# Second-pass scores of a rotary attention in a ring of four PSUM banks shared with the transposes, max parts on GpSimd

## The chip, the cores and the metric

One core of one Trainium2 chip. The metric is the device time of one execution in microseconds (us). The kernel before takes 1924.06 us, the median of 3 runs.

## The reference

A stack of four blocks, all float32, on x of shape (4, 1024, 128): rotary attention, FFN, attention with a position bias, FFN, each with a layer norm before it and a residual after it. Only the first is touched:

```python
q, k, v = split(layernorm(x) @ Wqkv)          # 16 heads of 8
q, k = rope(q), rope(k)
att = softmax(causal(q @ k.T * 8 ** -0.5))    # (4, 16, 1024, 1024)
x = x + (att @ v) @ Wo + bo
```

## The kernel before

Five engines run their own programs side by side, ordered by semaphores. The rotary attention (`rope_attention`) handles 16 **units** of four heads (4 batches x 16 heads / 4). A unit has two passes over the scores.

- **First pass** (`scores1`, L739, with a mask matmul L737 on diagonal tiles): TensorE computes the scores with queries on the partitions, 36 tiles of up to 128x512 a unit, in a ring of three PSUM banks (3 to 5). VectorE reduces each tile to row maxima (`banks`, L669). At the end it joins them (L674) and splits the negated maximum into three bf16 parts (`split_max`, L680 to L686). TensorE transposes the parts into bank 7 (`max_transposed`, L781), ScalarE copies them to SBUF (`max_row`, L646), and SP writes them with two DMAs (L533) into rows of the stacked queries, so that the second pass subtracts the maximum within its matmul.
- **Second pass** (`scores2`, L749): scores with keys on the partitions, 12 steps of four heads, each head one tile of up to 128x512, in a ring of three PSUM banks (0 to 2). ScalarE takes the exponential of each tile into `probs` (L626). GpSimd zeroes the causal triangle in the diagonal steps 0 to 3 and 8 to 11 (L572). TensorE multiplies with the values (`weighted`, L765, "the product") one step later, into bank 6. Steps 0, 4 to 8 have 512 columns; 1 and 9 have 384, 2 and 10 have 256, 3 and 11 have 128.
- **Outputs.** After step 3 and step 11 ScalarE copies bank 6 (`o_evac`, L615), TensorE transposes it into bank 7 (`o_transposed`, L774, at the end of steps 1 and 5), ScalarE copies that back (`o_back`, L609), VectorE takes the reciprocal of the sums (L690) and GpSimd normalises (L586).

The order on TensorE is written by hand. A step is the list below; a "place" holds the first-pass tiles of the next unit (steps 0 to 6) or of the one after it (steps 7 to 11), given by a table of weights (`PLACES`). Tiles 0 to 7 (the diagonal ones) stand in steps 7 and 8, tiles 8 to 14 in steps 9 to 11, tiles 15 to 35 in steps 0 to 6.

```python
IN_A_STEP = (0, "place", 1, "place", 2, "place", 3, "place", "product")
```

The bank of a tile is fixed by its number, and TensorE waits for the reader of the bank's last content:

```python
psS[n % RING]                                                    # second pass, RING = 3
pe.wait_ge(exp_done, u * (G4 * STEPS) + (n + 1 - RING))          # scores2
pe.wait_ge(p1_max, u * TILES + (n + 1 - RING))                   # scores1
```

A unit's second pass also waits at its start until its max rows have landed (`m_loaded`). TensorE's units 1 to 12 are a loop of three units a turn; the other engines' units, and TensorE's units 0 and 13 to 15, are written out. In unit 14 there is no first-pass work from step 7 on, in unit 15 none at all; pieces of the next block stand there in its place.

Of the kernel before, what the change touches and what calls it, by code (L numbers as in the profile page):

```python
# [20 lines left out]
P = 128  # L21
B, T, D = 4, 1024, 128
NT = B * T // P
CH = 512
# [435 lines left out]
assert TILES % RING == 0 and STEPS * G4 % RING == 0  # L460
# [28 lines left out]

def rope_attention(nc, g, block, f):  # L490
# [4 lines left out]
    with ExitStack() as c:  # L495
        sb = lambda name, shape, dt=F32: c.enter_context(nc.sbuf_tensor(name, shape, dt))
        sem = lambda name: g.ctx.enter_context(nc.semaphore(name))
        stack, vu, mx, m_all, mneg, mrest, mrow, oT, o_raw, rden = (
            g.stack, g.vu, g.mx, g.m_all, g.mneg, g.mrest, g.mrow, g.oT, g.o_raw, g.rden)
# [4 lines left out]
        joined, mneg1, mrest1, mneg2, mneg3, m_T, m_row, m_loaded = (  # L504
            sem("max_joined"), sem("mneg1"), sem("mrest1"), sem("mneg2"), sem("mneg3"), sem("m_T"), sem("m_row"), sem("m_loaded"))
# [58 lines left out]
        def _(pool):  # L564
            def zero_above(u, first, last=False):

                for n, s in enumerate(DIAG_STEPS):
# [20 lines left out]

            zero_above(0, True)
# [8 lines left out]
        def _(act):  # L598
# [6 lines left out]
            def o_back(n):  # L605
                act.wait_ge(o_T, n + 1)
                if not (isinstance(n, int) and n == 0):
                    act.wait_ge(o_norm, n)
                act.copy(o_raw[:, :, :, :], psX.rearrange("p (t j w) -> p t j w", t=TPC, j=G4)[:, :, :, 0:VW]).then_inc(o_in, 1)  # L609
# [7 lines left out]
            def half(u, i, first, ahead):  # L617
# [3 lines left out]
                for s, (qc, kt, off) in enumerate(SECOND_PASS):  # L621
                    for h in range(G4):
# [3 lines left out]
                        act.activation(pt[s % 3][:, h, off:CH], psS[(G4 * s + h) % RING][:, off:CH], ACT.Exp,  # L626
# [3 lines left out]
                    if s == 2 and not first:  # L630
                        o_back(u * 2 - 1)
                    if s == TPC + 2:
                        o_back(u * 2)
                    if s == TPC:
                        o_evac(u * 2, u * STEPS + TPC)
                    if ahead and s == MAX_T:
                        max_row(u + 1)
# [24 lines left out]
        def _(dve):  # L662
# [9 lines left out]
            def split_max(u):  # L672
# [3 lines left out]
                m = m_all[:, :].rearrange("x (p n) -> x p n", p=2)  # L676
                rest = mrest[:, :].rearrange("x (p n) -> x p n", p=2)
                if not (isinstance(u, int) and u == 0):
                    dve.wait_ge(m_T, u)
                dve.tensor_scalar(mneg[:, :, 0, :], m, -1.0, None, ALU.mult).then_inc(mneg1, 1)  # L680
                dve.wait_ge(mneg1, u + 1)
                dve.scalar_tensor_tensor(rest, m, -1.0, mneg[:, :, 0, :], ALU.mult, ALU.subtract).then_inc(mrest1, 1)
                dve.wait_ge(mrest1, u + 1)
                dve.tensor_copy(mneg[:, :, 1, :], rest).then_inc(mneg2, 1)
                dve.wait_ge(mneg2, u + 1)
                dve.tensor_tensor(mneg[:, :, 2, :], rest, mneg[:, :, 1, :], ALU.subtract).then_inc(mneg3, 1)  # L686
# [5 lines left out]
            def half(u, first, ahead=True, after=True):  # L692
                for s in range(STEPS):
                    if ahead and s == LATER:
                        split_max(u + 1)
# [18 lines left out]
            split_max(0)  # L714
# [10 lines left out]
        def _(pe):  # L725
# [18 lines left out]
            def scores2(u, i, s, h, first):  # L744
                qc, kt, off = SECOND_PASS[s]
                n = G4 * s + h
                if not (first and n < RING):
                    pe.wait_ge(exp_done, u * (G4 * STEPS) + (n + 1 - RING))
                pe.matmul(psS[n % RING][:, off:CH], k_side(i, h)[:, kt * P:(kt + 1) * P], q_side(i, h)[:, qc * CH + off:(qc + 1) * CH],  # L749
# [19 lines left out]
            def o_transposed(n, others):  # L769

                pe.wait_ge(o_out, n + 1)
                others()
                for t in range(TPC):
                    ins = pe.transpose(psX[:, t * P:(t + 1) * P], oT[:, t * P:(t + 1) * P], g.identf[:, :])  # L774
                ins.then_inc(o_T, 1)

            def max_transposed(u):
                pe.wait_ge(mneg3, u + 1)
                if not (isinstance(u, int) and u == 0):
                    pe.wait_ge(o_in, 2 * u - 1)  # L780
                pe.transpose(psX[0:3 * G4 * NQ, 0:P // 2].bitcast(BF16), mneg[:, :, :, :].rearrange("x p s n -> x (p s n)"), g.identb[:, :]).then_inc(m_T, 1)  # L781

            def half(u, i, first, ahead=True, after=True, filled=0):
                pe.wait_ge(m_loaded, 32 * (u + 1))
                for s in range(STEPS):
                    place = 0
                    for what in IN_A_STEP:
                        if isinstance(what, int):
                            scores2(u, i, s, what, first)
# [12 lines left out]
                    if s == 1 and not first:  # L802
                        o_transposed(u * 2 - 1, lambda: pe.wait_ge(m_row, u + 1))
                    if s == TPC + 1:
                        o_transposed(u * 2, (lambda: pe.wait_ge(m_row, u + 1)) if first else (lambda: pe.wait_ge(o_in, u * 2)))
# [27 lines left out]
            with pe.Fori(0, (UNITS - 4) // 3) as v:  # L833
                for k in range(3):
# [930 lines left out]
```

## Time and profile before

| what | us |
|---|---|
| median of 3 runs (1919.92 to 1930.53) | 1924.06 |
| the profiled execution's own time | 1917.62 |
| its span in the trace | 1915.9 |
| TensorE busy | 1809.5 |
| VectorE busy | 1346.6 |
| ScalarE busy | 1156.0 |
| GpSimd busy | 598.3 |
| second-pass scores, first to last start | 117.0 to 591.0 |

Busy times overlap, since the engines run side by side. The rotary attention takes about a quarter of the span. In the views by time, the number at a row's start is the time in us from the start of the span and the second one how long the instruction or the merged run of instructions lasts; what stands in brackets is the idle time of the engine before it and who ended it. A matmul's end is modelled, so successive matmuls overlap in the rows.

### The profile page before, as it was taken

What the parts mean: (1) busy time and instruction counts of PE and PEld (TensorE: products, weight loads), DVE (VectorE), ACT (ScalarE), POOL (GpSimd) and SP (SyncE); (2) the same over time, 40 slices, a digit from 0 to 9 for tenths busy, and PEclk for the clock granted to TensorE, in tenths of its full rate; (3) what the DMA queues carried; (4) which work ended last, traced back from release to release, by engine and by line L of the source; (5) the groups of instructions that cost most, each with busy time, mean ns of one, the idle gap of its engine ahead of it and who ended that gap; (6) DMA issues with size and microseconds to landing.
All of it is one profiled execution on the core that took longest, in us unless ns stands there. A gap on an engine that the chain in (4) does not pass through costs nothing. (4 is left out here: it accounts for less than half of the span.)

```text
span 1915.9 us, 42527 instructions
## 1 busy us (share of the span) xinstructions
PE 1809.5 (94%) x13817; PEld 1012.4 (53%) x13817; DVE 1346.6 (70%) x4161; ACT 1156.0 (60%) x2671; POOL 598.3 (31%) x891
## 2 busy tenths in 40 slices
PE   6799999999988889999999999999999999999988
PEld 3323333333323446666666666666666666666643
DVE  7788888888844766666767676667666666666755
ACT  5347777777775346666666565666666666666522
POOL 7502222122232223333333333333333333333311
PEclk9779999999999999999999999999999999999999
DMA  4401011110100110101001001001010010010011
GB/s 121 151 2 44 25 41 35 30 43 23 43 25 23 39 60 25 43 22 37 29 22 44 22 22 44 22 31 35 22 39 28 22 44 22 24 43 22 30 39 39
DMA packets 61848, 70.91 MB, mean 37 GB/s; under 512 B 8098, under 2 KB 50882, under 8 KB 61734
## 3 DMA queue, kind: packets, MB, share of 16 engines
q1 hardware_dynamic: 61318, 68.49, 11.5%
q10 hardware_dynamic: 416, 1.25, 0.2%
q14 instruction: 84, 0.69, 0.1%
q8 instruction: 30, 0.49, 0.1%
HBM read 36.84 MB, written 11.56 MB: 25 GB/s over the span
## 5 line engine op out<-in xcount | busy, mean ns | idle before, releaser
L1416 POOL TENSOR_SCALAR room<-room,b_rden 128x768 f32<-128x768 f32 (+7 forms) x512 | 375.1, 745 | 747.2 <-DVE b_rden L1504 743.7
L1496 DVE CUSTOM_DVE_ANT_0 room<-ps,band 128x768 f32<-128x768 f32 (+7 forms) x512 | 386.9, 756 | 186.5 <-PE ps L1606 132.5
L1448 ACT ACTIVATE room<-room,b_neg_max 128x768 f32<-128x768 f32 (+7 forms) x512 | 398.6, 779 | 67.5 <-DVE b_neg_max L1500 62.5
L669 DVE TENSOR_REDUCE row_max<-ps 128x1 f32<-128x512 f32 (+4 forms) x768 | 375.4, 550 | 81.9 <-PE ps L739 80.9
L626 ACT ACTIVATE probs<-ps 128x512 f32<-128x512 f32 (+3 forms) x768 | 328.7, 505 | 116.0 <-PE ps L749 108.0
L1459 ACT COPY probsT<-ps 128x512 f32<-128x512 f32 (+3 forms) x384 | 203.6, 530 | 277.2 <-PE ps L1617 277.1
L1617 PEld LDWEIGHTS ps<-identf,room 128*128 128x128 f32 x2304 | 262.3, 141 | 198.1 <-issue 118.4
L1617 PE MATMUL ps<-identf,room 128*128 128x128 f32 x2304 | 351.3, 279 | 2.6 <-ACT probsT L1459 2.0
L1606 PE MATMUL ps<-pair_qk 64*128 64x512 f32 (+3 forms) x1536 | 319.1, 520 | 4.5 <-DVE b_max L1496 4.4
L749 PE MATMUL ps<-stack 64*128 64x512 bf16 (+3 forms) x768 | 209.7, 332 | 36.3 <-ACT probs L626 28.5
L572 POOL TENSOR_SCALAR_AFFINE_SELECT probs<-probs 128x256 f32<-128x256 f32 x256 | 103.6, 406 | 388.2 <-ACT probs L626 383.2
L739 PE MATMUL ps<-stack 64*128 64x128 bf16 (+3 forms) x1152 | 206.1, 286 | 1.7 <-DVE row_max L669 0.7
L1514 DVE COPY probsT<-ps 128x512 f32<-128x512 f32 (+3 forms) x384 | 188.1, 490 | 16.6 <-PE ps L1617 16.3
L1606 PEld LDWEIGHTS ps<-pair_qk 64*128 64x128 f32 x1536 | 127.3, 186 | 112.2 <-issue 92.9
L749 PEld LDWEIGHTS ps<-stack 64*128 64x128 bf16 x768 | 59.9, 93 | 195.0 <-ACT probs L626 174.6
L765 PE MATMUL ps<-probs,v_unit 128*9 128x512 f32 (+3 forms) x1536 | 160.7, 490 | 0.4 <-POOL probs L572 0.4
L1630 PE MATMUL ps<-probsT,room 128*64 128x128 f32 x2304 | 154.4, 279 | 0.0
L1630 PE MATMUL ps<-probsT,pair_v 128*64 128x128 f32 x2304 | 154.0, 278 | 0.0
L1521 DVE COPY room<-ps 128x128 f32<-128x128 f32 x256 | 73.3, 286 | 100.3 <-PE ps L1630 100.3
L1582 PE MATMUL ps<-x_normT,w_pair 128*128 (+1 forms) x256 | 137.1, 619 | 0.0
L1630 PEld LDWEIGHTS ps<-probsT,room 128*64 128x64 f32 x2304 | 123.4, 137 | 25.5 <-issue 23.7
L1630 PEld LDWEIGHTS ps<-probsT,pair_v 128*64 128x64 f32 x2304 | 123.1, 136 | 25.8 <-issue 23.3
(175 smaller groups left out, 1737.0 us busy)
## 6 DMA issues: line engine op xcount, KB each, us to landing
batch_xT<-x_normT SPq DMA_DIRECT2D x33, 512.0 KB, 3.0
band<-bias_rows_dram SPq DMA_DIRECT2D x64, 128.0 KB, 2.1
stack<-qk_parts_dram SPq DMA_DIRECT2D x64, 96.0 KB
qk_parts_dram<-room SPq DMA_DIRECT2D x6, 768.0 KB, 5.3
stack<-qk_parts_dram SPq DMA_DIRECT2D x64, 64.0 KB
bias_rows_dram<-bias_rows_once_dram SPq DMA_DIRECT2D x16, 192.0 KB, 3.7
w_pair<-L_attn_b_Wq SPq DMA_DIRECT2D x33, 64.0 KB, 1.9
w_pair<-L_attn_b_Wk SPq DMA_DIRECT2D x33, 64.0 KB, 1.9
```

Of the source, the lines that this page charges most:

```text
L626: act.activation(pt[s % 3][:, h, off:CH], psS[(G4 * s + h) % RING][:, off:CH], ACT.Exp, scale=float(HD_A) ** -0.5).then_inc(exp_done, 1)
L669: ins = dve.reduce_max(mx[:, kind, (h % 2) * 2 + h // 2, qt:qt + tiles], src, AX.X)
L739: ins = pe.matmul(ps1[n % RING][:, col * P:(col + w) * P], q_side(i, h)[:, qt * P:(qt + 1) * P], k_side(i, h)[:, k0 * P:(k0 + w) * P], sta ...
L749: pe.matmul(psS[n % RING][:, off:CH], k_side(i, h)[:, kt * P:(kt + 1) * P], q_side(i, h)[:, qc * CH + off:(qc + 1) * CH], start=True, stop ...
L1416: pool.tensor_scalar(p, p, rden[:, t % SLOTS, h:h + 1], 1.0, ALU.mult, ALU.mult).then_inc(norm_done, 1)
L1448: act.activation(p, p, ACT.Exp, bias=mneg[:, t % SLOTS, h:h + 1], scale=1.0 / HD_B, accum_out=den[:, t % SLOTS, h:h + 1]).then_inc(exp_don ...
L1459: act.copy(pT[t % 2][:, h, q * GROUP:q * GROUP + nb, :].rearrange("p n q -> p (n q)"), psT[(g0 + q) % 2][:, 0:nb * P]).then_inc(t_out[mine ...
L1496: dve.tensor_tensor_reduce(out=sc[:, slot, h, 0:w], in0=psS[h][:, 0:w], in1=band[par][:, h, T - w:T], scale=1.0, scalar=LOW, op0=ALU.add, ...
L1514: dve.tensor_copy(pT[t % 2][:, h, q * GROUP:q * GROUP + nb, :].rearrange("p n q -> p (n q)"), psT[(g0 + q) % 2][:, 0:nb * P]).then_inc(t_o ...
L1606: ins = pe.matmul(psS[h][:, lo:hi], qk[par][rows, 0, qt * P:(qt + 1) * P], qk[par][rows, 1, lo:hi], start=True, stop=True)
L1617: ins = pe.transpose(psT[n % 2][:, (b % GROUP) * P:(b % GROUP + 1) * P], sc[:, t % SLOTS, h, b * P:(b + 1) * P], g.identf[:, :])
L1630: ins = pe.matmul(psO[h * HD_B:(h + 1) * HD_B, at:at + P], v[par][:, b, h * HD_B:(h + 1) * HD_B], pT[t % 2][:, h, b, :], start=b == 0, sto ...
```

## The change

1. **Second ring.** The second-pass scores, the transposes of the outputs and the transpose of the max parts now share one ring of four banks (7, 0, 1, 2). `second_ring` lists all their uses in TensorE's order; an item takes the bank of the item four places ahead of it in this list and waits for that one's reader (`ring_free`).
2. **ScalarE's copies.** `o_back` moves from behind the exponentials of steps 2 and 6 to ahead of them; `max_row` keeps its place in ScalarE's order (behind the exponentials of step 8).
3. **Max parts.** VectorE only joins the maxima; GpSimd splits the maximum (not negated) into its parts, behind the zeroing of step 3 and the normalising that follows it. ScalarE's copy of the transposed parts multiplies by -1.
4. **TensorE's loop** over units 1 to 12 is written out.

```diff
-psS = [bank(n) for n in range(RING)]
-psX = bank(7)
+psS = [bank(7), bank(0), bank(1), bank(2)]
+def ring(kind, n):
+    return psS[PLACE_2[kind, n] % RING_2]
...
+def second_ring():
+    order = [("max", 0)]
+    for u in range(UNITS):
+        for s in range(STEPS):
+            order += [("scores", u * (G4 * STEPS) + G4 * s + h) for h in range(G4)]
+            if s == 1 and u > 0:
+                order.append(("out", 2 * u - 1))
+            if s == TPC + 1:
+                order.append(("out", 2 * u))
+            if s == MAX_T and u + 1 < UNITS:
+                order.append(("max", u + 1))
+    return order
...
+def ring_free(kind, n):
+    at = PLACE_2[kind, n] - RING_2
+    if at < 0:
+        return
+    kind, n = ORDER_2[at]
+    if kind == "scores":
+        pe.wait_ge(exp_done, n + 1)
+    elif kind == "out":
+        pe.wait_ge(o_in, n + 1)
+    else:
+        pe.wait_ge(m_row, n + 1)
...
 # GpSimd, zero_above
+                    if n == 3 and not last:
+                        split_max(u + 1)
+            def split_max(u):
+                wait_alone(pool, joined, u + 1, g.seen_pool)
+                m = m_all[:, :].rearrange("x (p n) -> x p n", p=2)
+                rest = mrest[:, :].rearrange("x (p n) -> x p n", p=2)
+                if u > 0:
+                    pool.wait_ge(m_T, u)
+                pool.tensor_copy(mmax[:, :, 0, :], m).then_inc(mmax1, 1)
+                pool.wait_ge(mmax1, u + 1)
+                pool.tensor_tensor(rest, m, mmax[:, :, 0, :], ALU.subtract).then_inc(mrest1, 1)
+                pool.wait_ge(mrest1, u + 1)
+                pool.tensor_copy(mmax[:, :, 1, :], rest).then_inc(mmax2, 1)
+                pool.wait_ge(mmax2, u + 1)
+                pool.tensor_tensor(mmax[:, :, 2, :], rest, mmax[:, :, 1, :], ALU.subtract).then_inc(mmax3, 1)
...
 # ScalarE, half
                 for s, (qc, kt, off) in enumerate(SECOND_PASS):
+                    if s == 2 and not first:
+                        o_back(u * 2 - 1)
+                    if s == TPC + 2:
+                        o_back(u * 2)
+                    if ahead and s == MAX_T + 1:
+                        max_row(u + 1)
                     for h in range(G4):
...
-                act.copy(mrow[:, :], psX[0:3 * G4 * NQ, 0:P // 2].bitcast(BF16)).then_inc(m_row, 1)
+                act.mul(mrow[:, :], ring("max", u)[0:3 * G4 * NQ, 0:P // 2].bitcast(BF16), -1.0).then_inc(m_row, 1)
...
 # VectorE, split_max becomes join_max: the four instructions behind the join go
+                if u > 0:
+                    dve.wait_ge(mmax3, u)
                 dve.reduce_max(m_all[:, :], mx[:, :, :, :].rearrange("p k h q -> p (h q) k"), AX.X).then_inc(joined, 1)
...
 # TensorE
-            with pe.Fori(0, (UNITS - 4) // 3) as v:
-                for k in range(3):
-                    half(v * 3 + (k + 1), (k + 1) % 3, False, filled=v + ((k + 3) // 3 + 1))
+            for u in range(1, UNITS - 3):
+                half(u, u % 3, False, filled=(u + 2) // 3 + 1)
```

The first place is ScalarE's program around steps 1 to 3 of unit 1. `oT` (L615, L656 in the changed file) is the copy of bank 6, `o_raw` (L609, L650) the copy of the transposes, `probs` (L626, L673) the exponentials of a step. Before:

```order
L626 ACTIVATE probs0<-ps 128x512 [waits s2_done] x3
L615 COPY oT<-ps 128x512 [waits o_T,pv_done]
L626 ACTIVATE probs1<-ps 128x384 [waits pv_done,s2_done]
L626 ACTIVATE probs1<-ps 128x384 [waits s2_done] x3
L626 ACTIVATE probs2<-ps 128x256 [waits pv_done,s2_done]
L626 ACTIVATE probs2<-ps 128x256 [waits s2_done] x3
L609 COPY o_raw<-ps 128x144 [waits o_norm,o_T]
L626 ACTIVATE probs0<-ps 128x128 [waits pv_done,s2_done]
```

And in the changed kernel:

```order
L673 ACTIVATE probs0<-ps 128x512 [waits s2_done] x3
L656 COPY oT<-ps 128x512 [waits o_T,pv_done]
L673 ACTIVATE probs1<-ps 128x384 [waits pv_done,s2_done]
L673 ACTIVATE probs1<-ps 128x384 [waits s2_done] x3
L650 COPY o_raw<-ps 128x144 [waits o_norm,o_T]
L673 ACTIVATE probs2<-ps 128x256 [waits pv_done,s2_done]
L673 ACTIVATE probs2<-ps 128x256 [waits s2_done] x3
L673 ACTIVATE probs0<-ps 128x128 [waits pv_done,s2_done]
```

The copy of the transposes has moved ahead of the four exponentials of step 2 (and in the same way ahead of those of step 6).

The second place is GpSimd's program of one unit in the changed kernel, from the zeroing of step 3 to that of step 9 (L595 zeroes, L626 normalises, L613 to L619 split the maximum):

```order
L595 AFFINE_SELECT probs0<-probs0 128x2x128 [waits exp_done] x2
L626 TENSOR_TENSOR room<-o_raw,rden 128x4x32 [waits o_rden]
L613 CAST max_parts<-row_max_joined 128x2x16 [waits max_joined,m_T]
L615 TENSOR_TENSOR max_rest<-row_max_joined,max_parts 128x32 [waits mmax1]
L617 CAST max_parts<-max_rest 128x2x16 [waits mrest1]
L619 TENSOR_TENSOR max_parts<-max_rest,max_parts 128x2x16 [waits mmax2]
L595 AFFINE_SELECT probs2<-probs2 128x2x128 [waits exp_done] x2
L595 AFFINE_SELECT probs0<-probs0 128x2x128 [waits exp_done] x2
```

The four instructions that split the maximum are new there; before, the zeroing of step 8 followed directly on the normalising.

## Rows read from the trace of the kernel before

**Rows 1.** The page, its busy line and the group of L749.
```profile
PE 1809.5 (94%) x13817; PEld 1012.4 (53%) x13817; DVE 1346.6 (70%) x4161; ACT 1156.0 (60%) x2671; POOL 598.3 (31%) x891
L749 PE MATMUL ps<-stack 64*128 64x512 bf16 (+3 forms) x768 | 209.7, 332 | 36.3 <-ACT probs L626 28.5
```
**Rows 2.** ScalarE in order of time, units 6, 7, 13 and 14.
```profile
321.88 0.26 ACT L646 COPY max_rows<-ps 96x128 bf16<-96x128 bf16 x1 [1.19 <-PE ps L781]
...
332.93 1.21 ACT L626 ACTIVATE probs<-ps 128x256 f32<-128x256 f32 x4 [1.08 <-PE ps L749]
334.00 0.31 ACT L609 COPY o_raw<-ps 128x144 f32<-128x144 f32 x1
...
351.82 0.26 ACT L646 COPY max_rows<-ps 96x128 bf16<-96x128 bf16 x1 [1.18 <-PE ps L781]
...
531.35 0.26 ACT L646 COPY max_rows<-ps 96x128 bf16<-96x128 bf16 x1 [1.19 <-PE ps L781]
...
553.43 2.06 ACT L626 ACTIVATE probs<-ps 128x512 f32<-128x512 f32 x4
555.80 2.06 ACT L626 ACTIVATE probs<-ps 128x512 f32<-128x512 f32 x4 [0.31 <-PE ps L749]
```
**Rows 3.** Busy us: span; PE, PEld, DVE, ACT, POOL; clock; DMA share, GB/s.
```profile
311.40:341.35 29.95, 28.00 (x234) 9.71 (x234) 24.66 (x55) 22.18 (x54) 7.22 (x18) 1.00 0.13 35
322.36:331.81 9.45, 8.39 (x79) 2.95 (x78) 8.92 (x25) 7.87 (x22) 4.00 (x10) 1.00 0.15 38
343.72:351.70 7.98, 7.98 (x69) 3.07 (x65) 6.23 (x14) 5.07 (x10) 0.81 (x2) 1.00 0.00 1
```
**Rows 4.** TensorE in order of time, from step 8 of unit 6 to step 6 of unit 7.
```profile
321.58 0.26 PE L781 MATMUL ps<-identb,neg_max_parts 128*96 128x128 bf16 x1
...
330.06 0.38 PE L739 MATMUL ps<-stack 64*128 64x512 bf16 x1
330.76 0.33 PE L749 MATMUL ps<-stack 64*128 64x384 bf16 x1 [0.32 <-ACT probs L626]
331.05 1.05 PE L765 MATMUL ps<-probs,v_unit 128*9 128x512 f32 x8
332.03 0.66 PE L774 MATMUL ps<-identf,oT 128*128 128x128 f32 x4
...
332.85 0.38 PE L749 MATMUL ps<-stack 64*128 64x256 bf16 x2
333.37 0.28 PE L749 MATMUL ps<-stack 64*128 64x256 bf16 x1 [0.15 <-ACT probs L626]
...
334.56 0.28 PE L749 MATMUL ps<-stack 64*128 64x128 bf16 x3
...
335.16 0.23 PE L749 MATMUL ps<-stack 64*128 64x128 bf16 x1
...
339.47 0.38 PE L739 MATMUL ps<-stack 64*128 64x512 bf16 x1
...
341.58 0.59 PE L749 MATMUL ps<-stack 64*128 64x512 bf16 x2
...
342.43 0.39 PE L749 MATMUL ps<-stack 64*128 64x512 bf16 x1 [0.25 <-ACT probs L626]
```
**Rows 5.** VectorE in order of time: the join, step 2, steps 4 and 5.
```profile
313.79 0.26 DVE L674 TENSOR_REDUCE row_max_joined<-row_max 128x32 f32<-128x96 f32 x1
...
333.05 1.89 DVE L669 TENSOR_REDUCE row_max<-ps 128x1 f32<-128x512 f32 x3 [1.23 <-PE ps L739]
...
336.32 4.88 DVE L669 TENSOR_REDUCE row_max<-ps 128x1 f32<-128x512 f32 x8 [0.53 <-PE ps L739]
```
**Rows 6.** GpSimd: two groups by shape (busy, mean ns), and one zeroing.
```profile
L219 POOL TENSOR_TENSOR room<-qk_rest,room 128x1024 bf16<-128x1024 f32 x6 | 12.8, 2143 | 4.4 <-ACT room L302 4.4
L207 POOL TENSOR_TENSOR minus_mean_rstd<-minus_mean_and_var_eps,rstd 128x8 f32<-128x8 f32 x3 | 0.6, 202 | 0.2
...
330.00 0.41 POOL L572 TENSOR_SCALAR_AFFINE_SELECT probs<-probs 128x256 f32<-128x256 f32 x1 [0.57 <-ACT probs L626]
```
**Rows 7.** The window behind the two DMAs of the max rows, columns as in rows 3.
```profile
325.00:326.50 1.50, 1.35 (x16) 0.43 (x16) 1.19 (x4) 1.03 (x6) 0.81 (x2) 1.00 0.00 0
```

More of the change, by code:

```diff
@@ L459 @@
 RING = 3
-assert TILES % RING == 0 and STEPS * G4 % RING == 0
+RING_2 = 4
+assert TILES % RING == 0
 IN_A_STEP = (0, "place", 1, "place", 2, "place", 3, "place", "product")
@@ L608, in o_back @@
                     act.wait_ge(o_norm, n)
-                act.copy(o_raw[:, :, :, :], psX.rearrange("p (t j w) -> p t j w", t=TPC, j=G4)[:, :, :, 0:VW]).then_inc(o_in, 1)
+                act.copy(o_raw[:, :, :, :], (ring("out", n) if n < 2 * UNITS - 1 else psS[0]).rearrange("p (t j w) -> p t j w", t=TPC, j=G4)[:, :, :, 0:VW]).then_inc(o_in, 1)
             def o_evac(n, pv):
@@ L742, in scores1, with scores2 @@
                     ins.then_inc(p1_done, 1)
-            def scores2(u, i, s, h, first):
+            def ring_free(kind, n):
[9 more added lines that the diff above has]
+                    pe.wait_ge(m_row, n + 1)
+            def scores2(u, i, s, h):
                 qc, kt, off = SECOND_PASS[s]
[L746 to L749, printed above, removed]
+                n = u * (G4 * STEPS) + G4 * s + h
+                ring_free("scores", n)
+                pe.matmul(ring("scores", n)[:, off:CH], k_side(i, h)[:, kt * P:(kt + 1) * P], q_side(i, h)[:, qc * CH + off:(qc + 1) * CH],
                           start=True, stop=True).then_inc(s2_done, 1)
@@ L767, in weighted, with o_transposed @@
                 ins.then_inc(pv_done, 1)
-            def o_transposed(n, others):
+            def o_transposed(n, dst):
                 pe.wait_ge(o_out, n + 1)
-                others()
                 for t in range(TPC):
-                    ins = pe.transpose(psX[:, t * P:(t + 1) * P], oT[:, t * P:(t + 1) * P], g.identf[:, :])
+                    ins = pe.transpose(dst[:, t * P:(t + 1) * P], oT[:, t * P:(t + 1) * P], g.identf[:, :])
                 ins.then_inc(o_T, 1)
             def max_transposed(u):
[L778 to L781, printed above, removed]
+                pe.wait_ge(mmax3, u + 1)
+                ring_free("max", u)
+                pe.transpose(ring("max", u)[0:3 * G4 * NQ, 0:P // 2].bitcast(BF16), mmax[:, :, :, :].rearrange("x p s n -> x (p s n)"), g.identb[:, :]).then_inc(m_T, 1)
             def half(u, i, first, ahead=True, after=True, filled=0):
@@ L788, in half @@
                         if isinstance(what, int):
-                            scores2(u, i, s, what, first)
+                            scores2(u, i, s, what)
                         elif what == "product" and s > 0:
@@ L802, in half @@
                     if s == 1 and not first:
-                        o_transposed(u * 2 - 1, lambda: pe.wait_ge(m_row, u + 1))
+                        ring_free("out", u * 2 - 1)
+                        o_transposed(u * 2 - 1, ring("out", u * 2 - 1))
                     if s == TPC + 1:
-                        o_transposed(u * 2, (lambda: pe.wait_ge(m_row, u + 1)) if first else (lambda: pe.wait_ge(o_in, u * 2)))
+                        ring_free("out", u * 2)
+                        o_transposed(u * 2, ring("out", u * 2))
                     if ahead and s == MAX_T:
```

42 lines of the change are left out of this document (15 added, 27 removed).

## The prediction

> **What bounds the kernel now.** I read the page first, then one unit of the rotary attention cut out by windows, then the order in time of each engine inside that unit. The page [rows 1] shows TensorE busy 94% of the span and, for the second-pass scores (L749, 768 of them), waits on the exponential (L626). One unit of the attention lasts 29.92 us: ScalarE copies the max rows at 321.88 in one unit and at 531.35 seven units later [rows 2], so 209.47 / 7. In that time [rows 3] VectorE is busy 24.66 us, ScalarE 22.18 and GpSimd 7.22; no vector engine is full. TensorE shows 28.00 us of busy time, but it also shows waits, and these must be measured from start to start. In step 6 the scores of heads 1 and 2 start 0.22 us apart (the row at 341.58 holds both), head 3 should follow 0.22 after head 2, at 342.02, and starts at 342.43 [rows 4]: 0.41 us lost, of which the row shows 0.25 as idle. The reason is the ring of three banks: head 3 reuses the bank of head 0 of the same step, whose exponential must end first, and behind head 3 stand the product and the whole next step.
>
> So TensorE's program order is the bound, stretched by short waits: on ScalarE through the ring of score banks, and on VectorE through the other ring of three, that of the first-pass tiles. Steps 7 and 8 (the mask tiles) have no wait: TensorE is busy 7.98 of 7.98 us there [rows 3]. Nothing can be gained in them.
>
> **The change, part by part.** Step numbers are those of the second pass, 12 in a unit; "product" is L765; gains are per unit.
>
> *Step 8 end to the product in step 1.* With four banks no head waits for an exponential of its own step. The next limit is VectorE. In this stretch it reduces the 13 tiles 8 to 20 of the next unit in 322.36 to 331.81, 8.92 us busy [rows 3], and it would now run without its gaps: end at 331.28. The tile of place 2 in step 1 (number 20; its matmul now starts at 330.06 [rows 4]) needs the bank of tile 17, and so the end of 17's reduction. Three tiles lie behind that: 0.61 us for one whole row block (4.88 / 8, [rows 5]) and some 0.71 for each of two in two pieces, 2.03 in all. 331.28 - 2.03 = 329.25, and 0.15 for the release, an estimate from the 0.1 found below in step 5. Head 3 and the product follow within 0.4: 329.8, and I add 0.15 for handovers: 329.95. Now the product starts at 331.05 [rows 4]. **Gain 1.1 us.** The other condition is the zeroing of step 0 on GpSimd (L572, its last ends at 330.41 now [rows 6]); step 0 itself comes some 0.9 us earlier, so it is ready at about 329.5.
>
> *Steps 2 and 3.* In step 2 heads 1 and 2 start from 332.85 at 0.12 each, head 3 at 333.37 instead of 333.09: 0.28. In step 3 heads 0 to 2 start from 334.56, head 3 at 335.16 instead of about 334.90: 0.26 [rows 4]. Against this the copy of the transposes (L609, 0.31 us [rows 2]) moves ahead of the exponentials of step 2. It waits for the transposes, ends about 0.1 us after the first score of the step would be ready, and head 3 reuses its bank: minus 0.15. **Gain 0.4.**
>
> *Steps 4 and 5.* Here head 3's wait seems largest, but the place behind it starts at 339.47 [rows 4], and that is five reductions of 0.61 after VectorE's start at 336.32, plus 0.1: it waited for VectorE too [rows 5]. The product stands behind the place. **Gain 0.** This is the choice that most limits the sum.
>
> *Step 6.* **Gain 0.4**, the wait above. The moved copy ends before head 3 needs its bank.
>
> *Steps 7 and 8*: 0. Sum per unit: 1.1 + 0.4 + 0 + 0.4 = 1.9; I take **1.8**, since several of these estimates have no slack between them.
>
> *Max parts on GpSimd.* VectorE loses four instructions: behind the join at 313.79 [rows 5]. But in steps 7 and 8 it has 6.23 us of work in 7.98 [rows 3], so this gains nothing by itself. GpSimd gains four on 128x32. Nearest row: two inputs of 128x8 in 0.20 us; the farthest with the same output type, 128x1024, 2.14 us [rows 6]. I take 0.25 with the wait, near the small one, so 1 us for the chain. It starts at about 314.1 and is needed at 321.58, by the transpose of the parts [rows 4]: 7.5 us, and the queue behind it on GpSimd is the zeroing of step 8, wanted over 5 us later. Cost 0 for the 15 units, 0.1 to 0.3 us once at the start, where TensorE stands and waits for the first one.
>
> *The negation* goes into ScalarE's copy of 96x128: same size, 0.26 us now [rows 2]; 0 to 0.1. This copy and its two SP transfers must be done before the next unit's first score. The transfers' bytes have moved by 325.0: none move in the 1.5 us after it [rows 7]; the next unit begins at 327.35 now and at about 326.5 then. It holds, with over 1 us.
>
> *The loop unrolled on TensorE.* 12 of 16 halves were three copies in a loop. The copies of the max rows stand 29.94 us apart over a loop's edge (321.88 to 351.82), against 29.92 on the average of seven units, the last of them written out [rows 2]. So the edge costs 0.02, four times: 0.1 us. The Trainium skill (Runtime: NRT & Kernel Launch, section Instruction fetch mechanics) says that a taken branch breaks the sequential prefetch and can stall the fetch, and prefers full unrolling; by it the sum would grow by four fetch stalls. The rows show no such stall.
>
> *Other units.* Unit 14 has no first-pass work from step 7 on. Its plain steps take 2.37 us (553.43 to 555.80 [rows 2]), while ScalarE needs 2.06 for four less the 0.08 by which one overlaps the next, about 1.98: 0.39 each. Two such, and 1.2 of the 1.8 for its steps 0 to 6: 2.0. Unit 15: four such and some 0.2 in each of four others, 2.4. Unit 0 has steps 2 to 6 and 9 to 11, partly: 1.2.
>
> **Sum:** 13 x 1.8 + 2.0 + 2.4 + 1.2 = 29.0 us less. The profiled execution took 1917.62 us, so 1888.6. It lies 6.4 us under the median of the runs, 1924.06; from that median I forecast **1895**.
>
> A check of the method: the idle column alone has 0.32, 0.15 and 0.25 at three of my places, 0.72 a unit, which would make 12 us of the 29. The Trainium skill (Perfetto Trace Analysis, Identifying the Most-Contended Engine) says that matmul busy time is no good measure of TensorE's headroom because pipelined instructions look smaller; the 0.41 against 0.25 in step 6 agrees. By the busy column, the most that a unit could give is 1.95 us [rows 3].
>
> **The rivals.**
> (a) *The waits move on.* VectorE's ring of first-pass tiles or the zeroing on GpSimd takes over nearly everywhere, and only the 0.4 of step 6 and 0.25 of the first stretch remain. For it: VectorE is idle only 0.53 of 9.45 us in that stretch [rows 3]. Against it: afterwards it is idle 1.23 us before step 2's tiles [rows 5], so it isn't what holds the product of step 1 now. 13 x 0.65 + 2 = 10.5 us less, 1913.5. Chance 0.12.
> (b) *More.* If steps 4 and 5 give back their 1.0 as well (the place was not held by VectorE) and the deductions don't come: 3.3 a unit, about 50 us, 1874. Against it: the five reductions fit 339.47 too well. 0.05.
> (c) *The fourth bank doesn't do what it says*, because ScalarE now stands at the moved copies, waiting for the transposes before exponentials that it could do. Price: the 0.66 of four transposes [rows 4] and 0.31 of the copy [rows 2], twice a unit, 1.9: it eats the gain, 1924. Against it: those scores stand behind the transposes on TensorE, and ScalarE waits 1.08 us for them now [rows 2]. 0.05.
> (d) *Slower: the max parts come late from GpSimd.* Place: TensorE at the transpose of the parts, step 8's end. Price: whatever the four take beyond 7.5 us, 15 times. It begins to cost at 1.9 us an instruction, and decides at 2.4, where the excess eats 1.9 a unit. At 3 us each: 4.5 x 15 = 68 less 29, 39 slower, 1963. For it: the 2.14 of [rows 6] is 128x1024. Against it: its own size is 32 columns, and 8 columns took 0.20. 0.04.
>
> **How the numbers follow.** Forecast 0.74, (a) 0.12, (b) 0.05, (c) 0.05, (d) 0.04. The forecast's own range, 1.2 to 2.4 a unit and 4 to 7 for the others, is 20 to 38 less: 1886 to 1904, and I go 2 us lower for (b). To hold 8 in 10 the upper end goes toward (a): 1884 to 1912. A measurement of this kernel can tell 0.5%, 9.6 us. (a) lies on that bound: half of it counts as faster, half as the same. Faster 0.74 + 0.05 + 0.06 = 0.85; same 0.05 + 0.06 = 0.11; slower 0.04.
>
> **What the profile after would show.** Right: a unit of 28.1 us (27.5 to 28.7) between copies of the max rows; head 3 in step 6 no longer waiting on ScalarE; steps 7 and 8 still 8 us; VectorE without gaps from step 9 to step 1; steps 4 and 5 together unchanged at 5.5 us, with their waits on VectorE's reductions; the four GpSimd instructions under 0.4 us each and nobody waiting for the last. Wrong: a unit near 29.3 (a), near 26.6 with steps 4 and 5 shorter (b), ScalarE's longest waits at L650 (c), TensorE's at L823 (d), or a gain outside 117 to 595 us, where nothing was changed.

## The result and the profile after

| | before | after |
|---|---|---|
| median, us | 1922.12 (4 runs) | 1880.87 (4 runs, 1879.82 to 1882.52) |
| ratio | | 0.9773, 95% interval 0.975 to 0.9796 |
| span of the profiled execution | 1915.9 | 1879.1 |

The change makes the kernel 41.3 us faster. The page after, its busy line and the groups that answer to [rows 1]:

```profile
PE 1793.7 (95%) x13817; PEld 1002.2 (53%) x13817; DVE 1328.2 (71%) x4097; ACT 1154.0 (61%) x2671; POOL 614.0 (33%) x955
...
L771 PE MATMUL ps<-stack 64*128 64x128 bf16 (+3 forms) x1152 | 204.4, 287 | 8.2 <-DVE row_max L710 7.1
...
L793 PE MATMUL ps<-stack 64*128 64x512 bf16 (+3 forms) x768 | 183.5, 331 | 1.5 <-ACT probs L673 0.6
```

The waits of the second-pass scores on the exponential were 28.5 us and are 0.6; those of the first-pass tiles on VectorE are now the larger ones, 7.1 us. The same matmuls of L793 also show less busy time, 183.5 against 209.7 us, although their number and mean (331 and 332 ns) are alike. The busy column counts overlapping matmuls once, and now more of them overlap. So neither the idle nor the busy column gives the gain; the starts do. The 1.95 us that the prediction read from the busy column as the most that a unit could give was exceeded by 0.6.

ScalarE in order of time, the rows that answer to [rows 2] (the copy of the max rows is L687 now, of the transposes L650):

```profile
308.07 0.27 ACT L687 ACTIVATE max_rows<-ps 96x128 bf16<-96x128 bf16 x1 [1.19 <-PE ps L823]
...
317.31 0.28 ACT L650 COPY o_raw<-ps 128x144 f32<-128x144 f32 x1 [0.29 <-PE ps L817]
317.53 1.21 ACT L673 ACTIVATE probs<-ps 128x256 f32<-128x256 f32 x4
...
335.43 0.27 ACT L687 ACTIVATE max_rows<-ps 96x128 bf16<-96x128 bf16 x1 [1.18 <-PE ps L823]
...
499.93 0.27 ACT L687 ACTIVATE max_rows<-ps 96x128 bf16<-96x128 bf16 x1 [1.18 <-PE ps L823]
523.46 0.33 ACT L687 ACTIVATE max_rows<-ps 96x128 bf16<-96x128 bf16 x1
```

A unit lasts 27.36 us (308.07 to 335.43), against 29.92. One of the 13 is longer, 27.66 (444.90 to 472.56): there a product waits 0.32 us on the zeroing. The copy of the transposes now stands ahead of the exponentials of step 2 and waits 0.29 us, without holding anything. Windows over steps 9 to 6 and over steps 7 and 8, and over the stretch of VectorE's 25 reductions (columns as in [rows 3]):

```profile
308.55:317.21 8.66, 8.11 (x84) 2.62 (x82) 8.64 (x25) 7.88 (x22) 4.03 (x11) 1.00 0.16 40
307.96:327.34 19.38, 18.63 (x170) 5.72 (x169) 17.60 (x41) 16.89 (x46) 6.37 (x16) 1.00 0.21 54
327.34:335.33 7.99, 7.99 (x70) 3.07 (x66) 5.90 (x11) 5.21 (x10) 1.73 (x6) 1.00 0.01 2
```

Steps 7 and 8 last what they did, 7.99 us; all of the gain lies in the other ten steps. VectorE's 25 reductions, 8.92 us busy in 9.45 in [rows 3], are 8.64 busy in 8.66, without a gap. TensorE in order of time in the same unit, to compare with [rows 4]:

```profile
310.60 0.83 PE L809 MATMUL ps<-probs,v_unit 128*9 128x384 f32 x8 [0.18 <-POOL probs L595]
...
315.33 0.39 PE L771 MATMUL ps<-stack 64*128 64x512 bf16 x1 [0.27 <-DVE row_max L710]
315.33 0.33 PE L793 MATMUL ps<-stack 64*128 64x384 bf16 x1
315.64 1.05 PE L809 MATMUL ps<-probs,v_unit 128*9 128x512 f32 x8
...
321.12 0.39 PE L771 MATMUL ps<-stack 64*128 64x512 bf16 x1 [0.17 <-DVE row_max L710]
321.44 0.41 PE L809 MATMUL ps<-probs,v_unit 128*9 128x128 f32 x8
...
325.39 0.60 PE L771 MATMUL ps<-stack 64*128 64x512 bf16 x2
325.62 0.59 PE L793 MATMUL ps<-stack 64*128 64x512 bf16 x2
325.84 0.38 PE L771 MATMUL ps<-stack 64*128 64x512 bf16 x1
326.05 0.38 PE L793 MATMUL ps<-stack 64*128 64x512 bf16 x1
```

In step 6 (the last four rows) head 3 follows at 326.05, 0.43 us after the start of the row of heads 1 and 2, where it was 0.85 [rows 4], and with no wait. What is left is one wait on GpSimd's zeroing and two on VectorE's reductions. Set out by stretches, from the start of step 9 (321.77 before, 307.96 after) in us:

| stretch | ends before | ends after | gained | forecast |
|---|---|---|---|---|
| to the product in step 1 | 9.28 | 7.68 | 1.60 | 1.1 |
| to the end of step 3 | 14.10 | 11.95 | 0.55 | 0.4 |
| steps 4 and 5 | 19.58 | 17.43 | 0 | 0 |
| step 6 | 21.95 | 19.38 | 0.42 | 0.4 |
| steps 7 and 8, to the next step 9 | 29.93 | 27.36 | 0 | 0 |

GpSimd with the four instructions that it took over:

```profile
328.20 0.21 POOL L613 CAST max_parts<-row_max_joined 128x32 bf16<-128x32 f32 x1 [7.35 <-DVE row_max_joined L717]
328.49 0.25 POOL L615 TENSOR_TENSOR max_rest<-row_max_joined,max_parts 128x32 f32<-128x32 f32 x1
328.80 0.21 POOL L617 CAST max_parts<-max_rest 128x32 bf16<-128x32 f32 x1
329.10 0.25 POOL L619 TENSOR_TENSOR max_parts<-max_rest,max_parts 128x32 bf16<-128x32 f32 x1
```

They take 1.15 us from first start to last end and are done at 329.35; the transpose of the parts starts at 335.14.

Over the whole attention the sum is: the time from the first copy of the max rows to the last copy of the transposes was 593.94 - 104.81 = 489.13 us and is 554.79 - 106.67 = 448.12, so 41.0 less. The 13 distances between copies in units 0 to 13 give 32.8 of it (388.88 against 356.06), the one before them 0.5 (37.66 and 37.20), the distance into unit 14 3.2 (26.69 and 23.53), what follows 4.6 (35.90 and 31.33). Outside these two copies the profiled executions differ by 4.2 us the other way: the first copy comes 1.9 us later, and what follows the last one takes 1324.3 us against 1322.0. The second part has a cause in the trace: as the FFN after the last attention begins, TensorE's granted clock is 0.52 over 9 us where it was 0.81 (1784 to 1793 after, 1822 to 1831 before), so nearer to the 1.2 than to the 2.4 GHz level. From the transposes of `x_norm` to the first product with `w_down` it takes 14.3 us (1783.2 to 1797.6) where it took 11.9 (1822.5 to 1834.4).

### The profile page after: what moved, and what is told of

Same layout as the page of the kernel before. It is cut to its first block and busy times, and to the rows that moved or that the text cites. A ratio compares the mean times of both kernels' runs of the same rounds, so it can differ in the third digit from the quotient of the medians.

```text
span 1879.1 us, 41474 instructions
## 1 busy us (share of the span) xinstructions
PE 1793.7 (95%) x13817; PEld 1002.2 (53%) x13817; DVE 1328.2 (71%) x4097; ACT 1154.0 (61%) x2671; POOL 614.0 (33%) x955
## 5 line engine op out<-in xcount | busy, mean ns | idle before, releaser
L710 DVE TENSOR_REDUCE row_max<-ps 128x1 f32<-128x512 f32 (+4 forms) x768 | 369.6, 548 | 66.1 <-PE ps L771 64.3
L673 ACT ACTIVATE probs<-ps 128x512 f32<-128x512 f32 (+3 forms) x768 | 324.5, 507 | 63.2 <-PE ps L793 54.8
L793 PE MATMUL ps<-stack 64*128 64x512 bf16 (+3 forms) x768 | 183.5, 331 | 1.5 <-ACT probs L673 0.6
L595 POOL TENSOR_SCALAR_AFFINE_SELECT probs<-probs 128x256 f32<-128x256 f32 x256 | 103.1, 408 | 196.6 <-ACT probs L673 191.4
L771 PEld LDWEIGHTS ps<-stack 64*128 64x128 bf16 x1152 | 74.9, 96 | 102.8 <-DVE row_max L710 66.7
```

What stands on the lines that cost most here:

```text
L673: act.activation(pt[s % 3][:, h, off:CH], ring("scores", u * (G4 * STEPS) + G4 * s + h)[:, off:CH], ACT.Exp, scale=float(HD_A) ** -0.5).th ...
L710: ins = dve.reduce_max(mx[:, kind, (h % 2) * 2 + h // 2, qt:qt + tiles], src, AX.X)
L771: ins = pe.matmul(ps1[n % RING][:, col * P:(col + w) * P], q_side(i, h)[:, qt * P:(qt + 1) * P], k_side(i, h)[:, k0 * P:(k0 + w) * P], sta ...
L793: pe.matmul(ring("scores", n)[:, off:CH], k_side(i, h)[:, kt * P:(kt + 1) * P], q_side(i, h)[:, qc * CH + off:(qc + 1) * CH], start=True, ...
```

## The experiments

Three theories stood against each other: the fourth bank gives the gain (as forecast); the written-out loop or the max parts give part of it; VectorE's ring is what limits, so that a fourth bank there would do as well. "Unit" is the distance between two copies of the max rows in steady state. Each kernel is compared with the kernel before run on the same chip. e5_less_vector_after to e8_swap_one ran once each, beside one run of the kernel before (1919.97), so they are read by their traces.

**e1_unrolled.** The kernel before, with the loop alone written out:

```diff
-            with pe.Fori(0, (UNITS - 4) // 3) as v:
-                for k in range(3):
-                    half(v * 3 + (k + 1), (k + 1) % 3, False, filled=v + ((k + 3) // 3 + 1))
+            for u in range(1, UNITS - 3):
+                half(u, u % 3, False, filled=(u + 2) // 3 + 1)
```

> The kernel before with TensorE's loop over units 1 to 12 written out, nothing else. Theory A (the whole gain comes from the fourth bank; my sum was too small because the first stretch was priced too high): a unit stays at 29.9 us, total within 2 us of before. Theory B (the 0.76 us a unit that I did not forecast comes from the loop's register instructions that went, or from the parts that left VectorE): a unit of 29.2 to 29.5 us here, 5 to 10 us less in all.

Measured 1922.28 against 1920.59 us, ratio 1.0 (0.9988 to 1.0012); unit 29.75. So nothing in total, but 0.17 us a unit, between the two outcomes expected. The trace of before has it too: where steps 9 to 11 belong to unit 0, which was written out all along, the distance is 29.79 and not 29.92.

```profile
142.47 0.26 ACT L646 COPY max_rows<-ps 96x128 bf16<-96x128 bf16 x1 [1.19 <-PE ps L781]
...
172.26 0.26 ACT L646 COPY max_rows<-ps 96x128 bf16<-96x128 bf16 x1 [1.18 <-PE ps L781]
```

Unit 13 of the kernel before is written out from its first step, yet its distance, 501.44 to 531.35, holds steps 9 to 11 of unit 12, which are in the loop, and is 29.91. By the starts of the product, the looped steps 9 to 11 are 0.15 us longer: the product in step 11 starts 5.02 us after step 9 in unit 6 of the kernel before and 4.87 in this run. The trace of this run also shows a place where that is lost again: in unit 15, where TensorE's clock was at 1.00 throughout in before, it fell. Windows of 6 us of this run (columns as in [rows 3]):

```profile
558.00:564.00 6.00, 4.42 (x40) 0.98 (x37) 0.00 (x0) 4.48 (x15) 3.04 (x8) 1.00 0.30 106
564.00:570.00 6.00, 5.10 (x28) 1.53 (x28) 0.00 (x0) 3.80 (x10) 1.63 (x4) 0.74 0.03 10
570.00:576.00 6.00, 5.42 (x29) 1.46 (x29) 0.25 (x1) 2.63 (x11) 2.98 (x6) 0.50 0.12 45
...
582.00:588.00 6.00, 5.05 (x30) 2.51 (x32) 2.79 (x13) 3.43 (x8) 1.02 (x1) 0.83 0.00 0
```

From the copy at 557.83 to the last one at 599.17 it takes 41.34 us where before took 35.90. In this execution that is more than the 2.1 us (388.88 - 386.78) that the 13 distances gave. But this is the slowest of the ten executions (1924.13 us, median 1922.28), so the low clock does not show where the units' gain went in the others; that stays open.

**e2_parts_vector.** The kernel after, with the four instructions back on VectorE:

```diff
 # GpSimd
-                    if n == 3 and not last:
-                        split_max(u + 1)
 # VectorE, behind the join
+                dve.tensor_copy(mmax[:, :, 0, :], m).then_inc(mmax1, 1)
+                dve.wait_ge(mmax1, u + 1)
+                dve.tensor_tensor(rest, m, mmax[:, :, 0, :], ALU.subtract).then_inc(mrest1, 1)
...
```

> The changed kernel with the four instructions that split the maximum back on VectorE. Theory A: VectorE has room in steps 7 and 8, so a unit stays at 27.4 us and the time within 2 us of the changed kernel's 1881. Theory B: VectorE is the next bound, so 0.5 to 0.9 us a unit come back, 1889 to 1895.

Measured 1878.95, ratio 0.9778 (0.9753 to 0.9802), against 0.9773 with the parts on GpSimd; unit 27.36, the same to the hundredth. The first distance is 36.13 us instead of 37.20, but TensorE's granted clock was 0.50 in its first part, here for 17.4 us after the first copy and in the kernel after for 20.2, so the difference isn't tied to the parts. At the start the parts have a price on GpSimd: from the join to their transpose it takes 1.73 us in the kernel after and 1.30 here.

```profile
104.73 0.26 DVE L699 TENSOR_REDUCE row_max_joined<-row_max 128x32 f32<-128x96 f32 x1
106.03 0.31 PE L816 MATMUL ps<-identb,max_parts 128*96 128x128 bf16 x1 [2.46 <-DVE max_parts L711]
```

In the kernel after the same two rows stand at 104.55 and 106.28. Moving the parts gained nothing that can be measured.

**e3_ring3.** The kernel after with the one ring of three banks: all of the change but the fourth bank. (The last transposes of all stay in bank 7.)

```diff
-RING_2 = 4
+RING_2 = 3
-        psS = [bank(7), bank(0), bank(1), bank(2)]
+        psS = [bank(0), bank(1), bank(2)]
...
```

> The changed kernel with a shared ring of three banks (0, 1, 2) in place of four; the last transposes of all stay in bank 7. Parts on GpSimd, copies moved and loop written out as in the change. Theory A: head 3 waits for head 0 of its own step again, and the ring now holds the transposes as well: a unit of 29.9 to 30.6 us, 1918 to 1930. Theory B: some 10 us of the 41 stay, about 1910.

Measured 1921.42, ratio 0.9994 (0.9978 to 1.001); unit 29.75, as in e1_unrolled and just below the range expected. TensorE waits on the exponential again, here ahead of head 3 of step 1:

```profile
331.00 0.33 PE L793 MATMUL ps<-stack 64*128 64x384 bf16 x1 [0.32 <-ACT probs L673]
```

So without the bank the gain is gone, and the shared ring, the moved copies and the parts give nothing of their own: all that is left in a unit is the 0.17 of the written-out loop.

**e4_first_ring4.** The same, with bank 7 given to the first-pass tiles: their ring four, the second three.

```diff
-RING = 3
-RING_2 = 4
+RING = 4
+RING_2 = 3
...
-        psS = [bank(7), bank(0), bank(1), bank(2)]
+        psS = [bank(0), bank(1), bank(2)]
-        ps1 = [bank(RING + n) for n in range(RING)]
+        ps1 = [bank(3), bank(4), bank(5), bank(7)]
...
```

> The freed bank given to the other ring: first pass in four banks (3, 4, 5, 7), second-pass scores and transposes in three (0, 1, 2), the rest as in the change. If steps 4 and 5 are held by VectorE's ring of three as I forecast, they shorten from 5.48 us toward 5.1, but head 3's waits for its own step's exponential stay: a unit of 29.2 to 29.9 us, 1908 to 1922. If only ScalarE's ring counts, it is equal to the run with the shared ring of three.

Measured 1918.72, ratio 0.9985 (0.9973 to 0.9998); unit 29.68. The bank in VectorE's ring is worth 0.07 us a unit; in ScalarE's it is worth 29.75 - 27.36 = 2.39. The theory that VectorE's ring limited the kernel before falls. The 0.07 lies in steps 4 and 5, which take 5.41 us for 5.48: with VectorE's ring wider, head 3 of step 5 waits for ScalarE instead.

```profile
339.00 0.39 PE L793 MATMUL ps<-stack 64*128 64x512 bf16 x1 [0.59 <-ACT probs L673]
```

Both numbers hold for one of the two rings made wider while the other stays at three; what a bank in VectorE's ring is worth beside four in ScalarE's was not run.

**e5_less_vector_after, e6_less_vector_before.** VectorE made cheaper, in the kernel after and before: maxima of blocks wider than 128 keys are taken over their first 128 only, so 512-column tiles cost it less. TensorE's work is unchanged.

```diff
+                        if w > 1:
+                            src = src[:, :, 0:P]
```

> The changed kernel, with the row maxima of blocks wider than 128 keys taken over their first 128 keys only (the rest of the maximum is left out), so that VectorE needs about half the time for the first pass. Theory A (after the change VectorE's first-pass ring holds the first stretch and steps 4 and 5): steps 4 and 5 together fall from 5.48 us to about 4.5, the product of step 1 comes earlier by up to 0.4, a unit of 25.8 to 26.4 us. Rival: ScalarE or the zeroing holds them already; a unit stays at 27.0 to 27.4.

> The kernel before with the same part of the maximum left out. Theory A: there both rings hold steps 4 and 5 at the same time (head 3 at 0.08 us before the place), and ScalarE's ring alone holds the rest, so a unit stays at 29.7 to 29.9 us. Rival (VectorE held the kernel before): a unit falls by 1 us or more.

After: 1857.7 us and a unit of 26.54, so 0.82 less. It lies in steps 4 and 5, from 330.12 to 334.79, 4.67 us instead of 5.48, and the product of step 4 now waits for ScalarE:

```profile
325.85 1.05 PE L811 MATMUL ps<-probs,v_unit 128*9 128x512 f32 x8 [0.24 <-POOL probs L595]
...
330.12 0.39 PE L795 MATMUL ps<-stack 64*128 64x512 bf16 x1
...
333.23 1.04 PE L811 MATMUL ps<-probs,v_unit 128*9 128x512 f32 x8 [0.18 <-ACT oT L656]
...
334.79 0.39 PE L795 MATMUL ps<-stack 64*128 64x512 bf16 x1
```

The first row is the product of step 1: it starts 7.66 us after step 9, against 7.68, and shows what holds it when VectorE doesn't, the zeroing on GpSimd. In the kernel after both limits stand within 0.02 us of each other there. The unit came out just above the 25.8 to 26.4 that was expected, for that reason. Before: 1911.46, 8.5 less than the kernel before, but a unit of 29.92. The gain lies ahead of the steady units: against the trace of before, the first copy of the max rows comes 6.4 us earlier (98.42), and the first distance is 2.7 shorter (34.97). With three banks a cheaper VectorE gives a unit nothing. In steps 4 and 5 before, both rings held: head 3 of step 5, which started 0.08 us ahead of its place without a wait (339.39 and 339.47), now waits for ScalarE.

```profile
330.33 0.39 PE L751 MATMUL ps<-stack 64*128 64x512 bf16 x1 [0.51 <-ACT probs L626]
```

**e7_copy_late.** The kernel after, with the copy of the transposes between the third and fourth exponential of steps 2 and 6 instead of ahead of the first.

```diff
-                    if s == 2 and not first:
-                        o_back(u * 2 - 1)
-                    if s == TPC + 2:
-                        o_back(u * 2)
...
                     for h in range(G4):
+                        if h == 3 and s == 2 and not first:
+                            o_back(u * 2 - 1)
+                        if h == 3 and s == TPC + 2:
+                            o_back(u * 2)
```

> The changed kernel with the copy of the transposes between the third and the fourth exponential of steps 2 and 6 instead of ahead of all four. I deducted 0.15 us a unit for the copy ahead of step 2, and it did not show. If ScalarE never waits long at it, the later place is as good or a little worse, since head 3 waits for this copy: a unit of 27.3 to 27.8 us. If the moved copy costs something, 27.1 to 27.3.

This was missed by far: 1917.42 us, unit 29.89 in place of 27.3 to 27.8. TensorE in step 2 and in step 6:

```profile
335.44 0.28 PE L793 MATMUL ps<-stack 64*128 64x256 bf16 x1 [0.88 <-ACT o_raw L650]
...
345.31 0.39 PE L793 MATMUL ps<-stack 64*128 64x512 bf16 x1 [1.40 <-ACT o_raw L650]
```

The transposes take a place in the one ring, just ahead of the step's heads 0 to 2, so head 3 takes their bank, and it stands still until the copy has emptied it. Behind three exponentials that comes 0.88 and 1.40 us late. Bank and copy order are one change: neither e3_ring3 nor this kernel, which each lack one half, has a shorter unit than e1_unrolled (29.75, 29.89 and 29.75).

**e8_swap_one, e10_mixed, e11_mixed_halves.** Steps 7 and 8 are full of TensorE's work while VectorE holds TensorE in steps 4 and 5. Can work be exchanged? The first swaps the four mask tiles of step 8 with four plain tiles of steps 4 and 5; the second lets mask and plain tiles take turns in all four steps; the third does that with the plain tile in the other 64 rows of the array than the head score that it stands beside. They change the order of the first-pass tiles only, and keep the kernel's result.

```diff
 # e8_swap_one
+FIRST_PASS = [FIRST_PASS[n] for n in (0, 7, 2, 3, 4, 5, 6, 1, 8)]
...
 # e10_mixed
+MASKS, PLAIN = list(range(0, 8)), list(range(24, 32))
+SPOTS = list(range(0, 8)) + list(range(25, 33))
+TAKEN = {at: (MASKS if k % 2 == 0 else PLAIN)[k // 2] for k, at in enumerate(SPOTS)}
 # e11_mixed_halves
+TAKEN = dict(zip(list(range(0, 8)) + list(range(25, 33)),
+                 [0, 24, 2, 26, 25, 1, 27, 3, 4, 28, 6, 30, 29, 5, 31, 7]))
 # e10_mixed and e11_mixed_halves
+LEFT = [n for n in range(36) if n not in TAKEN.values()]
+TILE = [TAKEN[at] if at in TAKEN else LEFT.pop(0) for at in range(36)]
...
```

> The changed kernel with one group of four mask tiles (heavy on TensorE, the same on VectorE) moved from step 8 to the places of steps 4 and 5, and four plain tiles in their place. Theory A says that TensorE waits about 1 us for VectorE in steps 4 and 5 and VectorE 1.25 us for TensorE in step 8: a unit of 26.3 to 26.7 us, 10 to 15 us less than the changed kernel. If steps 4 and 5 are held otherwise, the mask tiles lengthen them by what step 8 gets shorter: 27.4 and no change.

> The changed kernel with the eight mask tiles and eight of the plain tiles taking turns in the places of steps 7, 8, 4 and 5, two of each in a step; all else as in the change, nothing left out. In the run with four mask tiles moved together the unit did not change, since each of the two stretches was held by one engine only: TensorE where the mask tiles stood, VectorE where they didn't. If the two engines' work evens out within a step, these four steps take about 12.4 us instead of 13.5: a unit of 26.2 to 26.6 us, 1863 to 1869. If the three banks of the first pass are too few to even it out, a unit stays at 27.0 to 27.4 us.

> Mask and plain tiles take turns as in the run before, but each tile now reads the other 64 rows of the stack than the head score beside it (in the run before this held for half of them only, and there the plain tile started 0.22 us after the score instead of together with it). If that is why these four steps took 3.46 us each instead of 2.9, they fall to about 3.0: a unit of 26.3 to 27.0 us, 1863 to 1874. If the loss has another cause, a unit stays at 27.8 us, 1884.

e8_swap_one: 1879.87, unit 27.34, so nothing, the second of the outcomes named. Step 8 fell from 4.09 to 2.87 us, and steps 4 and 5 grew from 5.48 to 6.67; step 8, now with four plain tiles, waits for VectorE in its turn (0.36 us at 330.30). Whole steps exchanged only move the pile.

e10_mixed: 1884.15, ratio 0.9785 (0.9755 to 0.9814), unit 27.85, against 26.2 to 26.6 expected: a miss. Steps 7 and 8 last 3.45 and 3.64 us (they were 3.90 and 4.09), 0.9 less together, but steps 4 and 5 take 6.86 instead of 5.48. e11_mixed_halves: **1870.92** (1870.66 to 1873.32), ratio 0.9721 (0.968 to 0.9763), unit 26.99, in the range expected, with 3.24 and 3.43 in steps 7 and 8 and 6.42 in steps 4 and 5. Rows show a difference: a head score and the plain tile behind it, in e10_mixed (same 64 rows) and then in e11_mixed_halves (opposite ones):

```profile
329.81 0.38 PE L798 MATMUL ps<-stack 64*128 64x512 bf16 x1
330.03 0.38 PE L776 MATMUL ps<-stack 64*128 64x512 bf16 x1
```

```profile
323.49 0.39 PE L797 MATMUL ps<-stack 64*128 64x512 bf16 x1
323.49 0.39 PE L775 MATMUL ps<-stack 64*128 64x512 bf16 x1
```

In the same rows the tile starts 0.22 us behind the score, in opposite rows together with it. In steps 4 and 7 mask and plain tiles take the same turns in both kernels, and the halves are what changed, one same-half pair a step: 2.81 to 2.60 us and 3.45 to 3.24. In steps 5 and 8 the plain tile now also goes ahead of the mask tile, and they are shorter by the same 0.22 and 0.21. e11_mixed_halves is the fastest version here, 10 us under the kernel after: 4.9 in the 13 distances, and 3.3 in the first distance (33.92 for 37.20), during which TensorE's clock was low for 3.3 us less, so not all of that is the order's; its first copy also comes 2.5 us earlier, and unit 14 and the rest give back 1.4.

## Why the prediction was wrong

The direction was right, and the gain came where it was placed. It was forecast at 29.0 us, and 41.0 came in the attention. The time, 1880.87, lies below the range, 1884 to 1912.

- **What bounds, and where.** Right. TensorE's order, stretched by the score ring: e3_ring3 and e4_first_ring4 show the bank in ScalarE's ring to be the whole gain. Step 6 gave 0.42 for 0.4, steps 4 and 5 nothing for nothing, and steps 7 and 8 stayed at 8 us. "It waited for VectorE too", on which the 0 of steps 4 and 5 rested, is shown from both sides: in the kernel after cheaper reductions shorten them by 0.81, in the one before they do not, and there widening VectorE's ring only hands the wait to ScalarE.
- **"Step 8 end to the product in step 1", 1.1.** The step that failed, mis-sized by 0.5 in each unit. VectorE's end was put at start plus busy time, 8.92. It ran the 25 in 8.64, which gives 0.28 of the 0.5. The rows of the same reductions before and after show why:

```profile
322.36 3.56 DVE L669 TENSOR_REDUCE row_max<-ps 128x1 f32<-128x128 f32 x10 [0.95 <-PE ps L739]
326.23 1.43 DVE L669 TENSOR_REDUCE row_max<-ps 128x1 f32<-128x256 f32 x4 [0.31 <-PE ps L739]
327.81 4.00 DVE L669 TENSOR_REDUCE row_max<-ps 128x1 f32<-128x256 f32 x11 [0.15 <-PE ps L739]
```

```profile
308.55 8.64 DVE L710 TENSOR_REDUCE row_max<-ps 128x1 f32<-128x128 f32 x25 [0.95 <-PE ps L771]
```

Successive reductions overlap in the rows: three take 1.89 us and eight 4.88 [rows 5], so each further one 0.60, but a single one is 0.68 or 0.69 long. That is an overlap of some 0.08. Before, the 25 had three gaps (0.31, 0.15, and one of 0.06 within the first row), and at each an overlap was missing from the busy time: 0.25 in all, and the remaining 0.04 is that the reduction behind a gap is 0.01 longer in the rows. So the busy time beside gaps is more than the engine needs. The other parts: the tile of place 2, put 1.88 us ahead of VectorE's end, starts 1.86 ahead of it (315.33 and 317.19), 0.02 the other way; 0.15 was added for a handover that isn't there; and 0.4 was taken from the place to the product where 0.31 is measured (315.33 to 315.64). Together 0.5. The Trainium skill (Perfetto Trace Analysis, Optimizing Scalar/DVE Operations) says that VectorE has an access overhead of about 125 ns on PSUM for each instruction, that the profiled latency is about twice this, and that the half for the write acknowledgement overlaps with the next instruction; the rows agree that there is an overlap, of 0.08 us here.
- **Steps 2 and 3, 0.4.** 0.55: the 0.15 deducted for the moved copy didn't come. But the reason for the fear was sound, as e7_copy_late shows: placed late, the same copy costs 2.5 us a unit.
- **The rounding of 1.9 to 1.8.** It stood for estimates without slack between them; each of them came in full or with more.
- **The loop, 0.1 in all.** Mis-sized: 0.17 us a unit with three banks (e1_unrolled). A distance over a loop edge was compared with the mean of seven units, but all seven had their steps 9 to 11 in the loop. The row at 172.26 would have told. Of the 2.56 gained in a unit, e1_unrolled has 0.17 and the bank with its copies 2.39, in this order; the bank with the loop kept was not run, and the 0.17 may be hidden there behind VectorE, which bounds that stretch. It is no stall at the loop's edges; every looped unit has it. What exactly in the looped code costs it stays open.
- **Units 14 and 15, 2.0 + 2.4.** 3.2 + 4.6 came. Unit 14 was given only 1.2 of a unit's 1.8, where the first stretch alone was worth 1.6, and unit 15 only 0.39 in each of four steps and 0.2 in each of four more. For unit 0 1.2 was forecast and 0.5 came. TensorE ran about half of it at the 1.2 GHz level, 19.0 us before and 20.2 after (columns as in [rows 3]; before, then after), which the prediction did not look at:

```profile
104.80:123.80 19.00, 18.41 (x86) 6.48 (x85) 14.08 (x33) 4.73 (x11) 1.63 (x4) 0.50 0.01 2
```

```profile
106.70:126.90 20.20, 19.55 (x92) 6.41 (x95) 15.34 (x36) 5.81 (x14) 2.05 (x5) 0.50 0.01 2
```

TensorE is 97% busy there, so at this clock its own work holds much of the unit, and the 1.2 us more of it after took part of the gain. That unit 0 is shorter in e6_less_vector_before does not show VectorE as its bound either, since there the low clock ended sooner too (14.7 us after the first copy). How the 0.7 divides stays open.
- **Max parts and negation, 0.** Right in a unit, by e2_parts_vector: 27.36 in both. At the start, from the join to the transpose, it costs 0.43 us (1.73 for 1.30), more than the 0.1 to 0.3 that were named.
- **The step from the sum to the median.** 6.4 us were added because the profiled execution lay that far under the median of before. After, the two agree (1880.88 and 1880.87). The runs of before spread over 10 us, those of after over 3.

In sum: the 13 distances gave 32.8 for 13 x 1.8 = 23.4, so 9.4 more; the last units 7.7 for 4.4, 3.3 more; unit 0 0.5 for 1.2, 0.7 less. That is 12.0, the distance from 29.0 to 41.0. Outside these copies 4.2 us were lost again in the profiled execution, and the 6.4 added for the median weren't there. So 1895 - 12.0 + 4.2 - 6.4 = 1880.8. Of rival (b) one half came, the deductions that don't show, and the other, steps 4 and 5, did not. Of the signs, the unit of 27.36 lies just below the 27.5 to 28.7 named; steps 4, 5, 7 and 8, head 3 in step 6, VectorE without gaps from step 9 to step 1 and the four GpSimd instructions came as named.

## What to carry to other kernels

Give the spare bank to the ring whose reader sits between two matmuls of the same step, even if the other ring's engine is the busier one (VectorE had 24.66 us of work in a unit, ScalarE 22.18): here 2.39 against 0.07 us a unit. When a ring is shared, the reader that empties a slot has to stand in its engine's order where the slot is wanted, or the bank gives nothing. And take an engine's shortest time for a list of instructions from a stretch in which it had no gap at all, since its busy time grows a little at every gap (here 8.92 us with three gaps, 8.64 with none). Small allowances at every step, all to the same side, put this forecast outside its range.

## What was not expected of the hardware

- Two 64-row matmuls start together if they lie in opposite halves of the rows, and 0.22 us apart in the same half, for 512 columns; the order of the tiles alone was worth 13 us (1884.15 and 1870.92), 11.1 of them in the 13 distances. The Trainium skill (TensorEngine Tiling (Array Packing), Key Properties) says that different tiles can execute in parallel; the rows above agree.
- Looped steps 9 to 11 are 0.15 us longer than the same steps written out.
- TensorE's granted clock fell to 0.50 (1.2 GHz) in unit 15 of e1_unrolled, after a stretch with 4.42 us busy of 6, while in the kernel before it stayed at 1.00 after stretches with 4.63 (558 to 564) and 4.04 (570 to 576), so the busy time alone does not tell the two apart. Unit 15 took 5.4 us longer, as much as the change gains in two units.
- In the traces of before and after, TensorE was at the 1.2 GHz level for about the first half of unit 0, although it was 97% busy there (18.41 of 19.00 us).
